# Another order for the setup of a fused AdaLN and ternary FFN kernel: loads on two queues, ternary passes moved

**Profile.** The page is one execution under the profiler, slowest core; times in us unless marked ns, Lnnn a source line. Parts: engine busy times, 40 slices in busy tenths (PEclk is TensorE's granted clock), DMA queues, the critical chain, the costliest instruction groups (busy, mean ns, idle before and its releaser), DMA issues.

```text
span 470.8 us, 6319 instructions
## 1 busy us (share of the span) xinstructions
PE 379.9 (81%) x1978; PEld 316.4 (67%) x1978; DVE 382.3 (81%) x630; ACT 233.4 (50%) x378; POOL 211.3 (45%) x192
## 2 busy tenths in 40 slices
PE   2566966996675989798979897989798969778996
PEld 1455865865554877687758775877587748666885
DVE  2966799968988799979997999799969986896352
ACT  1414621165266645764576466646664667464530
POOL 3440860552045816581567155725642466173011
PEclk9977997698568999899989998999899979998999
DMA  7971000570000000200020002000100010001011
GB/s 239 386 277 47 0 1 0 168 235 1 1 0 1 0 2 1 89 1 1 1 89 0 0 0 89 0 0 0 45 2 0 1 45 1 0 2 45 1 45 45
DMA packets 13416, 21.92 MB, mean 47 GB/s; under 512 B 1744, under 2 KB 10576, under 8 KB 12752
## 3 DMA queue, kind: packets, MB, share of 16 engines
q1 hardware_dynamic: 13392, 21.62, 13.2%
HBM read 17.42 MB, written 4.19 MB: 46 GB/s over the span
## 4 chain that ended last, share of the span: by engine, by line
PE 41%; DVE 35%; issue 14%; ACT 4%; POOL 3%; DMA 1%; SPq 0%; DVEq 0%; ACTq 0%; POOLq 0%
PE pbank L1254 11%; PE hbank L1150 8%; PE gbank L1196 6%; DVE hid_max L804 6%; PE gbank L1109 5%; DVE hq L835 5%; PE gbank L1222 3%; DVE hid L843 3%; DVE hid L794 2%; ACT hid L480 2%; POOL hid L431 2%; DVE hid L786 1%; PE hbank L1040 1%; DVE u_all L693 1%; DVE xq_lo L778 1%
## 5 line engine op out<-in xcount | busy, mean ns | idle before, releaser
L1254 PE MATMUL pbank<-wst,gelu 128*128 128x258 f32 x512 | 127.2, 385 | 0.6 <-DVE xs L906 0.2
L1254 PEld LDWEIGHTS pbank<-wst,gelu 128*128 128x128 f32 x512 | 93.6, 190 | 13.3 <-issue 0.5
L431 POOL TENSOR_TENSOR hid<-hid,scale_b 128x512 f32<-128x512 f32 x32 | 61.8, 1962 | 50.9 <-ACT scale_b L543 50.9
L480 ACT ACTIVATE hid<-hbank,convb_s,convw_s 128x512 f32<-128x512 f32 x64 | 49.3, 773 | 66.2 <-PE hbank L1150 43.7
L786 DVE SCALAR_TENSOR_TENSOR hid<-hbank,convw_s,hid 128x504 f32<-128x504 f32 x64 | 46.9, 740 | 32.9 <-ACT hid L480 32.6
L400 POOL TENSOR_TENSOR rstd<-ln_stat,minus_half 128x1 f32<-128x1 f32 x32 | 21.6, 676 | 112.0 <-DVE ln_stat L897 112.0
L1150 PE MATMUL hbank<-xq_hi,w1q 128*128 128x512 f32 x128 | 47.6, 455 | 22.0 <-DVE hid L794 20.5
L414 POOL TENSOR_TENSOR square_sum<-square_sum,square 128x512 f32<-128x512 f32 x36 | 46.0, 1278 | 29.9 <-ACT square L510 29.8
L804 DVE TENSOR_REDUCE hid_max<-hid 128x256 f32<-128x2048 f32 x16 | 58.9, 3686 | 0.0
L1109 PE MATMUL gbank<-modw_s,xm 128*128 128x256 f32 x128 | 41.2, 457 | 7.9 <-DVE y L736 7.9
L794 DVE SCALAR_TENSOR_TENSOR hid<-hbank,convw_s,hid 128x504 f32<-128x504 f32 x64 | 47.0, 734 | 0.0
(11 more groups left out here) (139 smaller groups left out, 634.7 us busy)
## 6 DMA issues: line engine op xcount, KB each, us to landing
xt_in<-in_x_t SPq DMA_DIRECT2D x8, 512.0 KB, 5.0
xs<-in_x SPq DMA_DIRECT2D x8, 512.0 KB, 8.1
xs<-in_dec_w SPq DMA_DIRECT2D x1, 3840.0 KB, 15.9
out<-xs SPq DMA_DIRECT2D x7, 512.0 KB, 3.0
hid<-in_w_t SPq DMA_DIRECT2D x2, 1024.0 KB, 8.5
gelu<-in_fc_t SPq DMA_DIRECT2D x1, 1024.0 KB, 19.2
gelu<-in_proj_t SPq DMA_DIRECT2D x1, 1024.0 KB, 21.2
modw_s<-in_mod_w SPq DMA_DIRECT2D x1, 256.0 KB, 2.8
```

The costliest lines, as they stand in the source:

```text
L431: nc.gpsimd.tensor_tensor(hid[:, c, :], hid[:, c, :], scale_b[:, :], ALU.mult).then_inc(mul_pool, 1)
L480: nc.scalar.activation(hid[:, c, :], hbank[c % 4][:, :], ACT.Identity, bias=convb_s[:, c:c + 1], scale=convw_s[:, c, 1:2]).then_inc(tap1_d ...
L1254: nc.tensor.matmul(pj[:, 0:C + 2], gelu[:, p, c, t * P:(t + 1) * P], wst[:, c, :], start=(c == 0), stop=(c == HC - 1))
```

**Starting point.**

| what | us |
|---|---|
| time, median of 3 runs (471.72 to 474.19) | 473.57 |
| span of the profiled execution | 470.8 |
| PE busy, DVE busy | 379.9, 382.3 |
| ACT busy, POOL busy | 233.4, 211.3 |
| coefficients of the demodulation complete (end of L654) | 16.94 |
| DVE's passes over w1 (L679, L681, L683), start and length | 18.53 and 2.92; 21.49 and 2.79; 24.32 and 2.79 |
| POOL's passes over w2 (L373, L375, L377), start and length | 18.41 and 1.97; 20.46 and 2.74; 23.29 and 2.74 |
| first and second demodulation of group 0 (L736), start | 27.03; 31.98 |
| scale of w2 on DVE (four small operations), start to end | 17.75 to 18.51 |
| transposes of group 0 on PE (L1127), start | 38.09 |
| first hidden matmul (L1150), start | 41.10 |
| decoder weights issued at, and to landing | 6.47, 15.9 |
| last big weight (proj) issued at, and to landing | 9.08, 21.2 |
| DVE's clip of 1024 elements a partition (L743) | 1.01 |

**Task.**

```python
# x: (64, 64, 256), cond_512: (64, 128), all float32
styles = w @ (affine_w * gain).T + affine_b
ws = weight[None, :, :] * styles[:, None, :]
dcoefs = rsqrt(sum(ws * ws, axis=2) + 1e-08)
xm = x * styles[:, None, :]
y = clip(einsum('blc,oc->blo', xm, weight) * dcoefs[:, None, :] + bias, -256, 256)
h = silu(depthwise_conv1d(bit_linear(y, w1)))      # w1: 1024 x 256, ternary by its mean |w1|
x = x + bit_linear(h, w2)                          # w2: 256 x 1024, ternary by its mean |w2|
# second block: per-sample low-rank weights, from W_dec and V, of cond_512
x = x + layernorm(gelu((x @ U_b @ V + bias_b) @ ternary(W_fc).T)) @ ternary(W_proj).T
```

**Change tried.** The loads are spread over two queues: `modw_s`, `w1` and the first group of x go on ACT's queue, the rest stays on SP, where the four decoder loads now come after `w2`, the second group of x, `fc` and `proj`. DVE no longer scales w2 ahead of its passes over w1, and it makes the third pass, and then w2's scale, between the two demodulations of group 0. PE's total for w2 moves between the two halves of the modulated product. POOL's ternary of w2 moves behind the modulation of group 1, and ACT waits for it only ahead of the fifth hidden chunk, the first to be written over w2's raw values.

```diff
--- before.py
+++ after.py
@@ -277,24 +277,21 @@
 
         @block.sync
         def _(sp):
+            sp.dma_start(stylew_s, style_w).then_inc(ld_style, 16)
             for h in range(2):
                 sp.dma_start(cond_s[:, h * BATCHES:(h + 1) * BATCHES], cond_t).then_inc(ld_style, 16)
-            sp.dma_start(stylew_s, style_w).then_inc(ld_style, 16)
             sp.dma_start(styleb_s[:, :], style_b).then_inc(ld_style, 16)
-            sp.dma_start(modw_s[:, :, :], mod_w).then_inc(ld_mod, 16)
             sp.dma_start(bias_s[:, :], mod_bias.to_broadcast([P, C])).then_inc(ld_mod, 16)
-            sp.dma_start(xt_in[:, 0, :, :], x_t[:, :, 0:GT]).then_inc(ld_xt[0], 16)
-            sp.dma_start(raw["w1"], w1_t.rearrange("p a b -> p (a b)")).then_inc(ld_w["w1"], 16)
             sp.dma_start(raw["w2"], w2_t.rearrange("p a b -> p (a b)")).then_inc(ld_w["w2"], 16)
             sp.dma_start(convw_s[:, :, :], conv_w).then_inc(ld_conv, 16)
             sp.dma_start(convb_s[:, :], conv_b).then_inc(ld_conv, 16)
+            sp.dma_start(xt_in[:, 1, :, :], x_t[:, :, GT:2 * GT]).then_inc(ld_xt[1], 16)
+            sp.dma_start(raw["fc"], fc_t.rearrange("p a b -> p (a b)")).then_inc(ld_w["fc"], 16)
+            sp.dma_start(raw["proj"], proj_t.rearrange("p a b -> p (a b)")).then_inc(ld_w["proj"], 16)
             sp.dma_start(decw_s, dec_w).then_inc(ld_dec, 16)
             sp.dma_start(decb_s[:, :, :], dec_b).then_inc(ld_dec, 16)
             sp.dma_start(declw_s, dec_last_w).then_inc(ld_dec, 16)
             sp.dma_start(declb_s, dec_last_b.to_broadcast([P, P])).then_inc(ld_dec, 16)
-            sp.dma_start(raw["fc"], fc_t.rearrange("p a b -> p (a b)")).then_inc(ld_w["fc"], 16)
-            sp.dma_start(raw["proj"], proj_t.rearrange("p a b -> p (a b)")).then_inc(ld_w["proj"], 16)
-            sp.dma_start(xt_in[:, 1, :, :], x_t[:, :, GT:2 * GT]).then_inc(ld_xt[1], 16)
             sp.dma_start(v_s, v_t).then_inc(ld_ln, 16)
             sp.dma_start(lnw_s[:, :], ln_w).then_inc(ld_ln, 16)
             sp.dma_start(lnb_s[:, :], ln_b).then_inc(ld_ln, 16)
@@ -439,6 +436,8 @@
                     ternary(2, "fc", raw["fc"], fc_quant)
                 if a2 is not None:
                     modulate(a2)
+                if isinstance(j, int) and s == -1:
+                    ternary(1, "w2", w2q[:, :, :].rearrange("p a b -> p (a b)"), w2_quant)
                 if isinstance(j, int) and s == 1:
                     centred_proj()
                 if e is not None and b is not None:
@@ -455,12 +454,14 @@
                     inverse_root(e, 3)
 
             modulate((0, 0))
-            ternary(1, "w2", w2q[:, :, :].rearrange("p a b -> p (a b)"), w2_quant)
             schedule(pool, step)
 
 
         @block.scalar
         def _(act):
+            act.dma_start(modw_s[:, :, :], mod_w).then_inc(ld_mod, 16)
+            act.dma_start(raw["w1"], w1_t.rearrange("p a b -> p (a b)")).then_inc(ld_w["w1"], 16)
+            act.dma_start(xt_in[:, 0, :, :], x_t[:, :, 0:GT]).then_inc(ld_xt[0], 16)
             act.wait_ge(setup_dve, 4)
             nc.scalar.activation(demod_b[:, 0, 0:C], demod_b[:, 1, 0:C], ACT.Sqrt).then_inc(setup_act, 1)
             act.wait_ge(consts_ready, 7)
@@ -559,8 +560,9 @@
                 setup = s if isinstance(j, int) else None
                 if setup == 0:
                     act.wait_ge(w1_quant, 3)
-                    act.wait_ge(w2_quant, 3)
                 for c in range(HC):
+                    if setup == 0 and c == HC // 2:
+                        act.wait_ge(w2_quant, 3)
                     if b is not None:
                         centre_tap(num(b), c)
                     if c in (2, 4) and a is not None:
@@ -673,15 +675,18 @@
                 nc.vector.reciprocal(wstat[:, n, 3:4], wstat[:, n, 2:3]).then_inc(wscale_step, 1)
                 dve.wait_ge(wscale_step, done + 4)
 
-            def ternary_w1():
+            def ternary_w1(part):
 
                 w = raw["w1"]
-                nc.vector.tensor_scalar(w, w, wstat[:, 0, 2:3], ROUND, ALU.mult, ALU.add).then_inc(w1_quant, 1)
-                dve.wait_ge(w1_quant, 1)
-                nc.vector.tensor_scalar(w, w, -ROUND, 1.0, ALU.add, ALU.min).then_inc(w1_quant, 1)
-                dve.wait_ge(w1_quant, 2)
-                nc.vector.tensor_scalar(w1q[:, :, :].rearrange("p a b -> p (a b)"), w, -1.0, None, ALU.max)\
-                  .then_inc(w1_quant, 1)
+                if part == 0:
+                    nc.vector.tensor_scalar(w, w, wstat[:, 0, 2:3], ROUND, ALU.mult, ALU.add).then_inc(w1_quant, 1)
+                elif part == 1:
+                    dve.wait_ge(w1_quant, 1)
+                    nc.vector.tensor_scalar(w, w, -ROUND, 1.0, ALU.add, ALU.min).then_inc(w1_quant, 1)
+                else:
+                    dve.wait_ge(w1_quant, 2)
+                    nc.vector.tensor_scalar(w1q[:, :, :].rearrange("p a b -> p (a b)"), w, -1.0, None, ALU.max)\
+                      .then_inc(w1_quant, 1)
 
             def decoder_unit(unit):
 
@@ -920,7 +925,14 @@
             def step(j, s):
                 _, a, b, d, e = stages(j, s)
                 setup = s if isinstance(j, int) else None
+                if setup == -1:
+                    weight_scale(0)
+                    ternary_w1(0)
+                    ternary_w1(1)
                 for c in range(HC):
+                    if setup == -1 and c == 2:
+                        ternary_w1(2)
+                        weight_scale(1)
                     if b is not None:
                         conv(b, [c])
                     if setup == 0 and c == 0:
@@ -995,9 +1007,6 @@
                     finish_tile(e, 2)
                     finish_tile(e, 3)
 
-            weight_scale(0)
-            weight_scale(1)
-            ternary_w1()
             schedule(dve, step)
 
 
@@ -1279,6 +1288,8 @@
                         decoder_unit(c // 2 + 1)
                     if c in (2, 4) and a is not None:
                         modulated(a, c // 2 - 1)
+                    if setup == -1 and c == 2:
+                        weight_total(1)
                     if setup == 1 and c == 4:
                         combined_weight()
                     if c in (5, 6) and d is not None:
@@ -1324,7 +1335,6 @@
                 fill(TT * HC - place[0])
 
             weight_total(0)
-            weight_total(1)
             schedule(pe, step)
 
 
```

**Estimate beforehand.** The setup's serial chain was taken as the bound: gains of 1.0, 3.5 and 1.0 us, part given back to late decoder loads, start the transposes 4.4 us earlier. Forecast 469.2 us, 8 times in 10 between 467.0 and 471.9 us.

**Outcome.** Slower: a run takes 0.74% more time than it did.

The changed kernel takes 476.81 us, the median of five runs (475.04 to 478.6), against 473.57 us before (471.72 to 474.19, five runs). The ratio is 1.0074, with a 95% interval of 1.0043 to 1.0106: slower by 2.0 to 5.0 us. The profiled execution has a span of 473.2 us, 2.4 us more than the one before.

What follows compares the result with a forecast made beforehand.

Steps and rivals of the forecast that it cites:

- the bias would land 1 us earlier: Setup, DVE's coefficients: they wait for the bias; with the modulation weights on the other queue, 1.0 us was counted as won.
- POOL's later passes over w2 would cost DVE some tenths: Setup, DVE's rounding: POOL's later passes over w2 run beside it, taken as some tenths; nothing waits for their end.
- taking the third pass over w1 and w2's scale out from ahead of the first demodulation would win: Setup, DVE: moving the 2.79 us pass and 0.76 us scale wins 3.5 us; faster remaining passes win 1.0 us.
- the estimated 2.1: Setup, DVE's two remaining passes over w1: some 2.1 us each instead of 2.8, no longer running beside POOL's passes.
- the late decoder loads would give back a microsecond: Setup, PE: decoder loads end near 30 us, 3.68 us of decoder units follow, so transposes start near 33.7 us.
- The rival that the prediction named for a slower kernel: Setup: decoder loads land only near 36.5 us, transposes start near 40 us, time 475.8 us; no separate chance given.
- a shift of the first hidden matmul reaches the end nearly whole: After the setup: steps follow at a fixed pace, so time won before 41.10 us reaches the end nearly whole.

**Why the prediction was wrong.**

The forecast was 469.2 us, faster, and slower by over 0.5% was given a chance of 0.05; the kernel takes 476.81 us, slower by a ratio of 1.0074 (1.0043 to 1.0106). **The main cause is two losses, about 5 us each, which together exceed the 7.1 us that the rest of the change wins on the chain: the setup's first small loads land late behind the big loads of the second queue (+5.3 us), and POOL's moved passes over w2 lie on top of DVE's rounding of the first group and stop it (+4.8 us).** With the loads put back as before, and the rest of the change kept, the kernel took 466.0 us, for that removes both; with the loads alone changed it took 477.24 us; with the changed kernel's passes over w2 merely held until the rounding was done it took 470.55 us.

- **That the bias would land 1 us earlier was the step that failed first.** It was sized from one transfer no longer standing ahead of it in its queue. The bias landed at 11.38 us instead of 6.86, though issued earlier: ACT's queue put 1.75 MB in flight (modulation weights, w1, first group of x) at the same time. Holding w1 and the first group of x until the bias had landed brought its time to landing from 8.8 us to 4.2 and the style bias from 6.7 to 2.5, with queues and order as changed. The coefficients were then complete at 16.65 us instead of 22.21. Even so the bias landed at 6.80 us, no more than 0.06 us earlier than before the change: of the forecast 1.0 us for taking the modulation weights off its queue that run shows nothing. (That run took 487.25 us for another reason: the held group of x then took 21.7 us to land.) Of the 5.3 us the late bias makes 4.5. The other 0.8 us (net) follow from it: DVE's squares of the styles now ran beside POOL's modulation of group 0, and one of them took 1.12 us instead of 0.28. The Trainium skill, in "DMA: Bandwidth & Descriptors", section "Issuing engines are not separate DMA queues", says that transfers started by different engines run on the same DMA engines and interleave; by that rule a small load shares its way with whatever another queue has in flight, and the trace agrees, with 8.8 us beside 3.8.

- **That POOL's later passes over w2 would cost DVE some tenths was the second.** They cost 4.8 us, a term that the sum put at nothing. The prediction had asked only who waits for the end of the passes (nobody), and not what DVE runs beside them. Three operations of the rounding, which take 0.17, 0.32 and 0.22 us elsewhere, took 1.71, 1.97 and 1.93 us, and each ended within 0.14 us of the end of a POOL pass. With the passes cut to 64 of 2048 columns, the operations were short again and the kernel took 470.75 us. With the passes whole but later it took 470.55 us, 6.3 us less than the changed kernel (0.9 of them from loads that landed earlier in that run), so it is the overlap that costs and not the work. The Trainium skill, "SBUF — State Buffer", section "Who interferes with whom", says that of DVE in a two-port mode and GpSimd whichever issues first has a shared port pair for its whole instruction, and that the other blocks fully. By that rule a short operation can cost as much as the long one beside it, and the trace agrees, with 1.71 us for an operation of 0.17 us; in which mode these operations ran no run shows.

- **The two losses are coupled.** POOL modulates the second group of x before its passes over w2, and with the loads as before that group landed last, at 32.35 us, after the rounding. With this one load moved up, POOL's passes began at 27.40 us and DVE's rounding was held again. (That kernel took 470.99 us instead of 466.0, but mostly because the moved load also made the decoder loads 1.1 us late: PE, at a granted clock of 0.50, was busy with the decoder units until 34.19 us, and the held rounding delayed the transposes only from there to 35.22.) That is why the loads alone (+4.6 us) and the rest alone (-6.7 us) do not add up to the measured +3.5 us.

- **That taking the third pass over w1 and w2's scale out from ahead of the first demodulation would win was right, and under-sized.** The gain between the coefficients and the first demodulation was 5.3 us where 4.5 was forecast. The passes take 1.29, 1.23 and 1.22 us with POOL idle, and not the estimated 2.1: DVE's and POOL's passes had been taking turns, and each of DVE's ended 1.07 to 1.08 us after one of POOL's had ended (20.38 and 21.45, 23.20 and 24.28, 26.03 and 27.11 us). The clip of 1.01 us, from which the 2.1 us were scaled, had itself run beside a POOL operation; with the loads put back it ran while POOL stood still, and took 0.69 us. After the change the first demodulation waits for PE and no longer for the passes.

- **A gain that was not forecast: the second half of the modulated product took 2.2 us instead of 4.1.** The granted clock over 28 to 32 us was 0.54 before, where PE had stood 6 us for DVE, and 1.00 after, where it had been at work until just before (1.00 is the level of 2.4 GHz, 0.50 that of 1.2). The reverse came later: after 7 us of standing still the transposes ran at a granted clock of 0.50 and took 1.97 us instead of 1.61, which is the 0.37 us lost up to the first hidden matmul.

```profile
28.00:32.00 4.00, 4.00 (x13) 3.28 (x14) 0.02 (x1) 1.75 (x2) 0.00 (x0) 0.54 0.96 353
```

```profile
28.00:32.00 4.00, 3.76 (x26) 3.28 (x25) 3.18 (x8) 2.17 (x3) 1.79 (x2) 1.00 0.42 140
...
40.00:44.00 4.00, 2.19 (x10) 2.10 (x10) 3.85 (x8) 1.51 (x3) 0.00 (x0) 0.50 0.00 0
```

These are stretches of the table by windows, one of the kernel before and then two of the changed kernel; the column behind the engines' busy times is the granted clock, 0.54, then 1.00 and 0.50.

- **That the late decoder loads would give back a microsecond did not come to pass.** They landed at 30.27 us, where the prediction had them, and PE was done with the decoder units at 34.06, but the rounding that the transposes also wait for was not done before 41 us. The rival that the prediction named for a slower kernel, decoder loads near 36.5 us, was not the cause either (its price by its own rows, 36.5 and 3.68 us, is 475.7 us and not 475.8).

- That a shift of the first hidden matmul reaches the end nearly whole held: it started 3.4 us later, and the time grew by 3.2 us by the medians; with the loads put back it started 6.75 us earlier than before the change, and the time fell by 7.9 us by the medians, 6.7 by the ratio.

**What to carry to other kernels.**

Loads on a second queue held up small loads on the first: before a big load is put there, look at what small loads the chain is waiting for in the same microseconds, and compare their time to landing before and after. When work moves on GpSimd, list the VectorE operations that will now run beside it, however short, since each may wait for a whole GpSimd pass; a wait on a semaphore that puts the passes behind the chain's short operations was worth some 5 us here. An earlier load can make a kernel slower: it can let an engine off the chain start sooner, into the chain's work, and it can make the loads behind it late.

**What the hardware showed that was not expected.**

- VectorE's tensor-scalar over 128 x 2048 float32 took 1.22 to 1.29 us alone and 2.79 to 2.92 us beside GpSimd's passes of the same size, which themselves grew from 1.90 to 2.74 us: the two took turns. Not every operation was held beside a pass: the reciprocals (0.18 us), a tensor-scalar of one element a partition (0.15 us) and the convolution's operations, which read PSUM (0.74 us), ran at their usual length.
- A load's time to landing depended on what the other queue had in flight in either direction: a bias of 128 KB took 8.8 us instead of 3.8 beside 1.75 MB of the other queue, and a group of x of 512 KB took 21.7 us when it was issued on the second queue after the first had been given over 7 MB.
